# A flamingo layer on eight cores: normalisations moved to ScalarE, splits in smaller parts, and a new order of the work

### Which function is being tuned?

```python
x = x + tanh(g_xattn[0]) * attention0(layernorm(x), ctx, ctx)          # 8 heads of 32
x = x + tanh(g_ffn[0]) * relu_ffn(layernorm(x))                        # 64 units of 16 hidden values
x = x + tanh(g_xattn[1]) * attention1(layernorm(x), ctx) * tanh(gate)  # own norm with gamma and beta, 16 heads of 64
x = x + tanh(g_ffn[1]) * experts(layernorm(x))                         # 32 routed experts, best 8, and 2 shared

def attention1(x, context):
    xn = normalise(x) * gamma + beta
    q, (k, v) = xn @ w_q, split(context @ w_kv)
    return softmax(q * 64 ** -0.5 @ k.T) @ v @ w_out + b_out
```

### What does the change do?

`norm2`'s rows are now made by ACT as x times the inverse deviation plus an offset, and POOL makes that offset. POOL's low parts of the attention weights are made in eighths (256 columns) in place of quarters, and those of the first five experts in thirds, of which gate and up need two. SP loads the first block and its context first, and each piece from an array of its own in DRAM. The ones of the warm-up are set behind the first normalisation, and the warm-up has seven products and two more later. The order of the calls changes on all engines; in many places a score or a value product goes ahead of a key projection. The core of the diff:

```diff
+                           ALU.mult, ALU.mult).then_inc(self.offset_ready, 1)
+
+    def apply_act(self, act, b):
+        act.wait_ge(self.offset_ready, b + 1)
+        act.activation(self.xn[:, b, :], self.k.x(b), ACT.Identity, bias=self.nbias[:, b:b + 1],
+                       scale=self.rstd[:, b:b + 1]).then_inc(self.xn_ready, 1)
+
     def apply(self, dve, b):
         group = next(g for g, (first, end) in enumerate(self.groups) if first <= b < end)
...
-        at = self.quarter(q)
-        pool.wait_ge(self.high_done[c], q + 1)
+    def low(self, pool, c, i):
+
+        at = slice(i * self.CHUNK // EIGHTHS, (i + 1) * self.CHUNK // EIGHTHS)
+        pool.wait_ge(self.high_done[c], i // 2 + 1)
         pool.tensor_tensor(self.l[c][:, at], self.raw[:, c % 2, at], self.h[c][:, at].bitcast(F32), ALU.subtract)\
             .then_inc(self.low_done[c], 1)
 
...
+    def lows_done(self, e, part=3):
+
+        return 3 * e + part if e < RING else 2 * RING + e + 1
+
+    def weights_low_third(self, pool, e, part):
+
+        at = slice(part * D, (part + 1) * D)
+        pool.wait_ge(self.high_done, e + 1)
+        pool.tensor_tensor(self.wl[:, e, at], self.raw[:, e % RAW, at], self.wh[:, e, at].bitcast(F32), ALU.subtract)\
+            .then_inc(self.low_done, 1)
 
     def weights_low(self, pool, e):
...
-        pe.wait_ge(self.low_done, e + 1)
+        pe.wait_ge(self.low_done, self.lows_done(e, 2))
...
         for b in range(NB):
+            if b == 0 and e < RING:
...
         @block.sync
         def _(sp):
-            k.load_piece(sp, 'b1')
             k.load_piece(sp, 'x0')
             k.load_piece(sp, 'ctxT0')
+            k.load_piece(sp, 'b1')
             k.load_piece(sp, 'x23')
             w.load_keys(sp, 0)
+            k.load_piece(sp, 'ctxT23')
             w.load_keys(sp, 1)
+            w.load_half(sp, 1, 0)
+            w.load_half(sp, 1, 1)
...
+            ex.load(sp, 0)
+            ex.load(sp, 1)
             ex.load(sp, 2)
-            ex.load(sp, 1)
-            ex.load(sp, 0)
             ex.load(sp, 3)
...
+            norm2.inverse_deviation(pool, 0)
+            norm2.offset(pool, 0)
+            norm2.offset(pool, 1)
             w.low(pool, 2, 2)
+            w.low(pool, 2, 3)
+            w.low(pool, 2, 4)
+            w.low(pool, 2, 5)
+            w.low(pool, 2, 6)
+            w.low(pool, 2, 7)
...
             a1.add_bias(pool, 1)
             norm2.inverse_deviation(pool, 1)
-            w.low(pool, 3, 3)
+            norm2.offset(pool, 2)
+            norm2.offset(pool, 3)
+            w.low(pool, 3, 6)
+            w.low(pool, 3, 7)
...
         @block.vector
         def _(dve):
+            norm0.moments(dve, 0)
+            norm0.apply(dve, 0)
             k.set_ones(dve)
-            norm0.moments(dve, 0)
             norm0.moments(dve, 1)
-            norm0.apply(dve, 0)
             a0.queries(dve, 0)
+            norm0.moments(dve, 2)
...
             proj.copy(dve, False, 19)
-            norm2.apply(dve, 2)
-            norm2.apply(dve, 3)
             a1.maxima(dve, 0)
             proj.low_input(dve, 1)
             a1.maxima(dve, 1)
...
             ffn.hidden(act, 1, 0)
             ffn.hidden(act, 1, 1)
             ffn.hidden(act, 1, 2)
+            ffn.hidden(act, 1, 3)
+            norm2.apply_act(act, 0)
+            norm2.apply_act(act, 1)
             proj.copy(act, True, 12)
-            w.high(act, 2, 3)
-            ffn.hidden(act, 1, 3)
             ffn.hidden(act, 1, 4)
...
             proj.copy(act, True, 16)
             proj.copy(act, True, 18)
+            norm2.apply_act(act, 2)
+            norm2.apply_act(act, 3)
             proj.copy(act, True, 20)
-            w.high(act, 3, 3)
             proj.copy_input(act, 21)
             a1.exponentials(act, 0, 0)
             a1.exponentials(act, 0, 1)
+            a1.exponentials(act, 1, 0)
             proj.copy(act, True, 22)
...
         @block.tensor
         def _(pe):
-            k.warm_up(pe, 6)
+            k.warm_up(pe, 7)
             a0.transposed(pe, 0)
-            a0.transposed(pe, 1)
+            k.warm_up(pe, 2)
             a0.scores(pe, 0, 0)
             a0.scores(pe, 0, 1)
+            a0.transposed(pe, 1)
+            a0.transposed(pe, 2)
             proj.fill(pe, 0)
-            a0.transposed(pe, 2)
             a0.transposed(pe, 3)
...
-            proj.fill(pe, 11)
             ffn.transposed(pe, 1)
             ffn.last_product(pe, 0)
             ffn.first_product(pe, 1)
+            proj.fill(pe, 11)
             proj.fill(pe, 12)
```

More of the change, by code:

```diff
@@ L114, in load_piece @@
         at = slice(columns((BLOCK0, BLOCK1)[p], first).start, columns((BLOCK0, BLOCK1)[p], last).stop)
-        sp.dma_start(self.blocks[p][:, at], self.a[f"block{p}"][0][:, at]).then_inc(self.piece_loaded[name], 16)
+        sp.dma_start(self.blocks[p][:, at], self.a[f"piece_{name}"][0]).then_inc(self.piece_loaded[name], 16)
     def load_context(self, sp, p):
         sp.dma_start(self.cv[:, 2 * p:2 * p + 2, :],
-                     self.a["ctx"][0][:, 2 * p * D:2 * (p + 1) * D].rearrange("p (b d) -> p b d", b=2))\
+                     self.a["ctx"][p].rearrange("p (b d) -> p b d", b=2))\
           .then_inc(self.cv_loaded[p], 16)
@@ L195, in inverse_deviation, with offset @@
             .then_inc(self.rstd_ready, 1)
+    def offset(self, pool, b):
+        pool.wait_ge(self.rstd_ready, next(g for g, (_, end) in enumerate(self.groups) if b < end) + 1)
+        pool.tensor_scalar(self.nbias[:, b:b + 1], self.mv[:, b, 0:1], self.rstd[:, b:b + 1], -1.0,
+                           ALU.mult, ALU.mult).then_inc(self.offset_ready, 1)
[3 more added lines that the diff above has]
+                       scale=self.rstd[:, b:b + 1]).then_inc(self.xn_ready, 1)
     def apply(self, dve, b):
@@ L237, in load_keys @@
     def load_keys(self, sp, q):
-        half = self.CHUNK // 2
-        at = slice(q % 2 * half // 2, (q % 2 + 1) * half // 2)
-        sp.dma_start(self.raw[:, self.KEY, self.quarter(q)], self.k.a["attn_kv"][self.KEY, q // 2][:, at])\
+        sp.dma_start(self.raw[:, self.KEY, self.quarter(q)], self.k.a["attn_keys"][q])\
           .then_inc(self.key_loaded[q], 16)
@@ L1323, in _ @@
             norm0.inverse_deviation(pool, 3)
+            w.context_low(pool, 0)
+            w.low(pool, 0, 0)
             a0.mask_keys_pool(pool, 2)
+            w.low(pool, 1, 0)
             a0.mask_keys_pool(pool, 3)
-            w.low(pool, 1, 0)
-            w.context_low(pool, 0)
             w.low(pool, 1, 1)
-            w.low(pool, 0, 0)
             w.low(pool, 1, 2)
             w.low(pool, 1, 3)
+            ffn.hidden_biases(pool)
+            k.gate_biases(pool)
+            w.low(pool, 1, 4)
@@ L1332, in _ @@
+            w.low(pool, 1, 5)
+            w.low(pool, 1, 6)
+            w.low(pool, 1, 7)
+            norm1.inverse_deviation(pool, 0)
             w.low(pool, 0, 1)
-            k.gate_biases(pool)
             w.low(pool, 0, 2)
+            ffn.add_bias(pool, 0)
+            norm1.inverse_deviation(pool, 1)
+            ffn.add_bias(pool, 1)
             w.low(pool, 0, 3)
-            norm1.inverse_deviation(pool, 0)
-            norm1.inverse_deviation(pool, 1)
-            ffn.add_bias(pool, 0)
@@ L1339, in _ @@
-            ffn.hidden_biases(pool)
+            w.low(pool, 0, 4)
+            w.low(pool, 0, 5)
+            w.low(pool, 0, 6)
+            w.low(pool, 0, 7)
+            w.context_low(pool, 1)
+            ffn.add_bias(pool, 2)
+            norm1.inverse_deviation(pool, 2)
             w.low(pool, 3, 0)
-            w.context_low(pool, 1)
-            ffn.add_bias(pool, 1)
+            w.low(pool, 3, 1)
             w.low(pool, 2, 0)
-            norm1.inverse_deviation(pool, 2)
             w.low(pool, 2, 1)
@@ L1346, in _ @@
             norm1.inverse_deviation(pool, 3)
-            w.low(pool, 3, 1)
-            w.low(pool, 2, 2)
+            w.low(pool, 3, 2)
+            w.low(pool, 3, 3)
+            norm2.inverse_deviation(pool, 0)
+            norm2.offset(pool, 0)
+            norm2.offset(pool, 1)
+            w.low(pool, 2, 2)
+            w.low(pool, 2, 3)
[3 more added lines that the diff above has]
+            w.low(pool, 2, 7)
+            w.low(pool, 3, 4)
@@ L1349, in _ @@
+            w.low(pool, 3, 5)
             a1.add_bias(pool, 0)
-            norm2.inverse_deviation(pool, 0)
-            w.low(pool, 2, 3)
-            ffn.add_bias(pool, 2)
             ffn.add_bias(pool, 3)
-            w.low(pool, 3, 2)
             a1.add_bias(pool, 1)
             norm2.inverse_deviation(pool, 1)
-            w.low(pool, 3, 3)
+            norm2.offset(pool, 2)
+            norm2.offset(pool, 3)
+            w.low(pool, 3, 6)
+            w.low(pool, 3, 7)
             a1.add_bias(pool, 2)
@@ L1360, in _ @@
             router.low(pool, 0)
-            ex.weights_low(pool, 0)
             a1.add_bias(pool, 3)
+            ex.weights_low_third(pool, 0, 0)
```

(193 more changed lines are left out.)

76 lines of the change are left out of this document (37 added, 39 removed).

### What did one profiled run look like?

How to read it: one execution, slowest core, us unless ns; L and a number is a source line. 1 busy time by engine, 2 the same in 40 slices (tenths; PEclk the granted TensorE clock), 3 DMA queues, 4 the chain that set the end, 5 groups by cost and what they waited for, 6 DMA issues and landing times.

```text
span 255.8 us, 4829 instructions; the slowest of 8 cores (252.8 to 255.8 us)
## 1 busy us (share of the span) xinstructions
PE 245.1 (96%) x1692; PEld 211.6 (83%) x1692; DVE 179.7 (70%) x385; ACT 147.4 (58%) x391; POOL 120.4 (47%) x114
## 2 busy tenths in 40 slices
PE   7799999889899999999999999999999999999994
PEld 5577768669798889898888888888888888888893
DVE  2636668876598998749784767676676868676776
ACT  2878996683989997543374445353535444353422
POOL 2467893744300160675689653534444353535202
PEclk9689999999999999999999999999999999999999
DMA  6960440000500001106044233232423233240002
GB/s 126 305 251 1 167 167 3 0 0 3 183 5 0 3 4 61 65 5 179 3 119 126 77 111 122 66 122 64 126 71 113 84 103 119 66 125 0 0 3 82
DMA packets 7799, 20.66 MB, mean 81 GB/s; under 512 B 864, under 2 KB 1632, under 8 KB 7520
## 3 DMA queue, kind: packets, MB, share of 16 engines
q1 hardware_dynamic: 7488, 20.09, 25.0%
q10 hardware_dynamic: 288, 0.26, 0.3%
HBM read 19.83 MB, written 0.52 MB: 80 GB/s over the span
## 4 chain that ended last, share of the span: by engine, by line
PE 83%; DVE 9%; issue 2%; DMA 2%; ACT 1%; DVEq 1%; POOL 0%; SPq 0%; ACTq 0%
PE banks L67 21%; PE banks L69 20%; PE banks L68 20%; PE banks L335 4%; PE banks L738 3%; PE banks L753 3%; PE banks L772 3%; PE banks L462 2%; DMA block<-in_block 2%; DVE x_normed L200 1%; DVE block L1187 1%; PE banks L478 1%; PE banks L641 1%; PE banks L488 1%; PE banks L445 1%
## 5 line engine op out<-in xcount | busy, mean ns | idle before, releaser
L1146 POOL TENSOR_TENSOR w_low<-w_raw,w_high 128x768 fp32r<-128x768 f32 x34 | 62.9, 1852 | 51.9 <-ACT w_high L1120 51.9
L1135 ACT ACTIVATE gu_high<-gu 128x512 fp32r<-128x512 f32 (+1 forms) x35 | 21.6, 619 | 71.9 <-PE banks L69 66.4
L1187 DVE SCALAR_TENSOR_TENSOR block<-banks,combine,block 128x256 f32<-128x256 f32 x130 | 54.0, 477 | 1.8 <-PE banks L69 1.8
L69 PE MATMUL banks<-hT_low,w_high 128*128 128x512 f32 (+1 forms) x144 | 54.9, 381 | 0.0
L68 PE MATMUL banks<-hT_high,w_low 128*128 128x512 f32 (+1 forms) x144 | 54.6, 379 | 0.0
L67 PE MATMUL banks<-hT_high,w_high 128*128 128x512 f32 (+1 forms) x144 | 54.5, 378 | 0.1
L1156 DVE TENSOR_TENSOR gu<-silu,banks 128x512 f32<-128x512 f32 x34 | 23.3, 686 | 37.1 <-ACT silu L1127 37.0
L67 PE MATMUL banks<-w_high,gu_high 128*128 128x256 f32 x136 | 38.0, 280 | 0.5 <-DVE block L1187 0.5
L68 PE MATMUL banks<-w_high,gu_low 128*128 128x256 f32 x136 | 37.8, 278 | 0.0
L69 PE MATMUL banks<-w_low,gu_high 128*128 128x256 f32 x136 | 37.7, 278 | 0.0
L69 PEld LDWEIGHTS banks<-hT_low,w_high 128*128 128x128 f32 x144 | 27.1, 188 | 4.8
(11 more groups left out here) (153 smaller groups left out, 478.3 us busy)
## 6 DMA issues: line engine op xcount, KB each, us to landing
w_raw<-in_experts SPq DMA_DIRECT2D x34, 384.0 KB, 3.2
attn_w_raw<-in_attn_w SPq DMA_DIRECT2D x2, 1024.0 KB, 5.8
attn_w_raw<-in_attn_kv SPq DMA_DIRECT2D x4, 256.0 KB, 6.3
attn_w_raw<-in_attn_kv SPq DMA_DIRECT2D x2, 512.0 KB, 9.4
block<-in_block SPq DMA_DIRECT2D x3, 256.0 KB, 5.5
constants_b<-in_pack_b SPq DMA_DIRECT2D x1, 607.0 KB, 10.8
ctx<-in_ctx SPq DMA_DIRECT2D x2, 256.0 KB, 10.0
out_x<-block SPq DMA_DIRECT2D x2, 128.0 KB, 1.8
```

Of the source, the lines that this page charges most:

```text
L69: return pe.matmul(out, ah, bl, start=False, stop=last)
L1135: act.activation(self.gh[:, e % 2, t], self.gu[:, e % 2, t], ACT.Copy).then_inc(s["hi_done"], 1)
L1146: pool.tensor_tensor(self.wl[:, r, :], self.raw[:, e % RAW, :], self.wh[:, r, :].bitcast(F32), ALU.subtract)\
L1187: dve.scalar_tensor_tensor(xb, self.outputs(e, b), self.router.comb[:, b, e:e + 1], xb, ALU.mult, ALU.add)\
```

### How fast was the old version?

| what | value |
|---|---|
| time, median of 3 runs | 257.93 us (256.84 to 258.88) |
| the profiled execution's own time | 257.68 us |
| its span, slowest core | 255.8 us |
| PE busy | 245.1 us, 96% |
| DVE, ACT, POOL busy | 179.7, 147.4, 120.4 us |
| PE busy in 0 to 20, 20 to 40, 40 to 60, 60 to 70 us | 16.8, 19.3, 18.3, 8.8 us |
| PE busy in 70 to 100 us | 30.0 us |
| DMA queue of the loads | 20.1 MB, 25% of the 16 engines' span |

### What did the forecast say?

TensorE, busy 96% of the span, was taken to bound the kernel. From 257.9 us, a start loss of about 1.0 and an idle credit of 2.9 gave 256.0 us, range 252.5 to 259.5.

### Did it help?

New time over old: 1.0064, so slower.

The changed kernel takes 259.22 us (median of 14 runs, 258.78 to 260.60) against 257.86 us for the kernel before (14 runs too). That is 1.4 us more by the medians; the ratio of the runs is 1.0064, with a 95% interval of 1.0043 to 1.0085, so it is slower by 0.6%. The time lies in the predicted range, on the other side of the kernel before than forecast.

What follows compares the result with a forecast made beforehand.

Steps and rivals of the forecast that it cites:

- The cost of the late start: At the start: real work begins near 10.4 instead of 6.95 us, costing 3.5 us, plus 0.5 us for two more products.
- Two credits: About 3 us of work time back from the full clock at the start, and 2.9 us from idle time further on.
- The late warm-up: At the start: ones set behind the first normalisation, warm-up from near 5.4 instead of 1.17 us; costs 3.5 plus 0.5 us.
- The clock: At the start: full clock from the first score on, instead of near half from 9 to 15 us; about 3 us back.
- The reason given: For the full clock, about 3 us: block and context loaded first, and no idle time ahead of the scores.
- The credit of 2.9 us from the idle time between 20 and 70 us: TensorE, 20 to 70 us: reordered fills and earlier expert weights win 2.9 us of roughly 3.5 us idle.
- reordered fills and earlier expert weights: Between 20 and 70 us: what the forecast named with its 2.9 us credit from roughly 3.5 us idle.
- the two named waits: Further on than the start: 1.1 us waited for the low input and 0.8 us for the normalised rows.
- The 0.6 us weight copy: ACT, ahead of the second input copy: ACT loses this copy of 0.6 us; offsets on GpSimd give some back.
- The rival for slower: Late warm-up buys nothing; GpSimd's and ACT's rearranged splits stall TensorE, clock falls: about 261 us; slower by over 1% 0.18.

### Why was the prediction wrong?

The main cause of the measured outcome is one moved line. The ones of the warm-up are set behind the first normalisation, so PE starts its warm-up at 5.64 us instead of 1.17 and comes to its first transposition at 10.9 us instead of 6.7 (medians of the cores). With that line alone put back to the head of DVE's list, the changed kernel took 256.65 us in place of 259.22, 0.5% faster than the kernel before.

The forecast was 256.0 us, faster by 1.9 us. The cost of the late start was foreseen. Two credits set against it, of about 3 us each, failed: under 1 us came of either (0.9 and 0.75 us, medians). With either of them at its size the time would have come out some 0.7 us below the kernel before (an estimate, 1.4 us more less the missing 2.1), so the sign turned on both.

**The late warm-up, forecast at 3.5 us and 0.5 us for two more products.** Right in mechanism, a little small: the first transposition was expected near 10.4 us and came at 10.62 us on the slowest core, 10.9 in the median, 4.2 us later than before. The two products took 1.03 us. The start was the largest cost.

**The clock, forecast to give back about 3 us.** This step failed in its size, and its reason was wrong. The clock did stay up: in the changed kernel the granted clock is 1.00 from the first score on, on all cores of the profiled execution. But the size was taken from one core. Before, the profiled core lost 3.4 us to half clock, the lower level of 1.2 GHz (its mean granted clock from 6 to 20 us was 0.76, and 14 times 0.24 is 3.4), three cores lost 1.7 and four lost nothing. The median gain was 0.9 us. Nor could the slowest core's loss come off the time in full: less its own loss each, core 7's span of 255.8 us is 252.4, and core 0, which lost nothing, then is the slowest at 254.7. That is an estimate of 1.1 us at most. The Trainium skill says of this, in "TensorE: Matmul & The Clock Gate", section "Part 1: The HAM clock gate", that the slow level is the default which activity lifts, and that the count of slow products changes from run to run. The trace agrees with the first: in the kernel before, PE's first four warm-up records took 0.46 us each on every core, against 0.26 us for such records in the changed kernel at 10.83 us. The count differs between the cores of one execution already, as all twelve records took 5.49 us on core 0 and 4.55 us on core 7; from run to run no trace here shows it, with one execution traced of each kernel.

The reason given, block and context loaded first, was by the runs neither needed nor enough to keep the clock. With the old order of loads and the ones set late, no core lost any time to it; with the new order, the ones first and six products alone, all eight lost 1.7 to 3.5 us. Nor did the loads bring the first scores forward. Two rows of ACT from the kernel before (core 7), then from the changed kernel (core 3):

```profile
3.65 1.28 ACT L272 ACT_TABLE_LOAD   x1 [3.65 <-DMA block<-in_block]
...
7.47 1.69 ACT L556 ACTIVATE qT<-block 128x256 f32<-128x256 f32 x4
```

```profile
6.79 1.28 ACT L284 ACT_TABLE_LOAD   x1 [6.79 <-DMA block<-in_piece_b]
...
8.62 0.89 ACT L568 ACTIVATE qT<-block 128x256 f32<-128x256 f32 x2
```

ACT's first work, the high part of the context, needs the piece `b1` (the second sequence's rows and context), which the change moved from the first to the third load. The table load of 1.28 us now starts when that piece lands, at 5.57 to 6.79 us on the eight cores against 3.60 to 3.83 before, so ACT starts masking the keys of the first scores at 8.62 us instead of 7.47. The late warm-up hides this, as PE gets there only at 11.79 us; with the ones set first PE waits for these keys ahead of the scores, 0.42 to 1.93 us.

**The credit of 2.9 us from the idle time between 20 and 70 us.** This step failed in its mechanism too. Adding the windows of PE between 20 and 70 us, the slowest core idles 3.6 us before and 3.1 us after: 0.4 us came, not 2.9. The medians of the cores are 3.54 and 2.79 us. This much belongs to the new order and not to the late start: the kernel before with the ones set late idles 3.50 us there, the changed kernel with the ones set first 2.95. The credit was given to "reordered fills and earlier expert weights" without naming which waits would go. Of the two named waits, the 1.1 us for the low input of the second pair is 1.1 us after, and the 0.8 us for the normalised rows became 0.5. The feed-forward step's waits for its normalised rows, 1.1 us, went on the slowest core, and new ones of 0.8 us (a copy of keys), 0.3 and 0.2 us came.

The path that leads to the wait of 1.1 us did not get shorter. These are three rows of the timeline of the changed kernel, slowest core:

```profile
61.87 0.50 POOL L202 TENSOR_SCALAR n_offset<-n_mv,n_rstd 128x1 f32<-128x1 f32 x2
...
62.17 1.09 ACT L207 ACTIVATE x_normed<-block,n_offset,n_rstd 128x256 f32<-128x256 f32 x2 [1.47 <-POOL n_offset L202]
...
63.40 0.63 PE L336 MATMUL banks<-block,x_normed 128*128 128x128 f32 x4 [0.47 <-ACT x_normed L207]
```

Two offsets of 0.50 us together and two rows on ACT in 1.09 us stand where DVE made two rows in 0.73 us. From the residual to the turned rows it is 4.73 us (58.67 to 63.40) against 4.35 before (58.49 to 62.84). The 0.6 us weight copy that ACT no longer makes ahead of the second input copy was given back there. Handing these rows back to DVE did not help either: that kernel took 260.37 us, so the new place of the normalisation is not the cause.

**The rival for slower, a stall by the rearranged splits and a fallen clock, about 261 us.** It did not come that way. The clock held, none of PE's ten longest waits is for GpSimd, and the only new wait of size is 0.8 us for a copy of keys by ACT.

Summed by medians: 4.2 us later at the first product; then 1.3 us less idle time (0.75 of it between 20 and 70 us) and 0.9 us less clock loss, against 0.5 us more busy time, counted without the clock loss (93.9 to 94.4 us). The two extra products take 1.03 us of that; what makes up for the other half is not shown. That leaves 2.5 us; the experts start 2.2 us later, the spans are 2.0 us longer and the time 1.4 us (259.22 less 257.86).

### What carries over to other kernels?

Warm-up products were free only in time in which TensorE had nothing else to do; set late they cost 2.6 us. So let what they need be ready at the very start, and fill the later wait ahead of the first real work with one or two more. With fewer products ahead of the late start the kernel ran at 257.95 us against 259.22, so here slow first work that starts early beat fast work that starts late. A credit for idle time must name the wait that goes and follow what then ends last. Where a state differs from core to core, its price is read from all cores: with the slowest core cured, the next one sets the time. And a load that is moved back delays whatever waits for it first, here ACT's table load.

### What did the runs show of the hardware that was not expected?

How long TensorE idled doesn't alone tell whether the clock falls. These are the first transpositions of the kernel before on core 7 and on core 3, in one execution:

```profile
6.95 0.44 PE L445 MATMUL banks<-block,x_normed 128*128 128x128 f32 x2 [1.23 <-DMA block<-in_block]
```

```profile
6.86 0.44 PE L445 MATMUL banks<-block,x_normed 128*128 128x128 f32 x2 [1.25 <-DMA block<-in_block]
```

Ahead of the second transposition both idled 0.84 us. From 9 to 15 us the granted clock was 0.50 and 0.52 on core 7 and 1.00 on core 3. With the ones set first and two products behind the transposition it held over 0.42 to 1.93 us of idle time ahead of the scores, on all eight cores of its profiled execution; with six products ahead and none behind it fell on all eight, after 2.00 to 3.47 us. The two products put 1.03 us of work between transposition and scores, and shorten the idle time by it. Which of the two keeps the clock is not shown, and what set core 7 apart from core 3 stays open.

The granted clock of a stretch can stand at 1.00 while products still run at the slow pace: in the kernel with two products ahead, the windows from 6 to 12 us show 1.00 on core 7, yet the four records of 256 columns from 8.00 us on take 1.91 us, against 1.03 us for the same four in the changed kernel at 10.83 us.
